# Shifting the tokens on VectorE before GpSimd's product in a fused conditioning and gated feed-forward kernel

**Trace summary.** How to read it: one execution, slowest core, us unless ns; L and a number is a source line. 1 busy time by engine, 2 the same in 40 slices (tenths; PEclk the granted TensorE clock), 3 DMA queues, 4 the chain that set the end, 5 groups by cost and what they waited for, 6 DMA issues and landing times.

```text
span 179.7 us, 4202 instructions
## 1 busy us (share of the span) xinstructions
PE 171.5 (95%) x1139; PEld 157.7 (88%) x1139; DVE 147.1 (82%) x343; ACT 137.0 (76%) x268; POOL 121.1 (67%) x234
## 2 busy tenths in 40 slices
PE   7988998999999999999999999999999999999883
PEld 3557887999999999999999999999999999999763
DVE  2669898979988898889987888888898998777982
ACT  2279678977777778887888788888888888888930
POOL 1665996977777877777777788777777786233440
PEclk9999999999999999999999999999999999999999
DMA  5991121123322222222223223221222211213212
GB/s 170 323 355 64 43 77 33 32 59 88 91 88 88 88 88 67 71 67 63 83 88 88 88 88 88 78 67 62 85 68 81 60 58 58 64 58 114 64 34 88
DMA packets 14990, 15.78 MB, mean 88 GB/s; under 512 B 1665, under 2 KB 13826, under 8 KB 14978
## 3 DMA queue, kind: packets, MB, share of 16 engines
q1 hardware_dynamic: 14978, 15.64, 28.0%
HBM read 11.44 MB, written 4.19 MB: 87 GB/s over the span
## 4 chain that ended last, share of the span: by engine, by line
PE 73%; DVE 8%; ACT 6%; DMA 4%; POOL 3%; issue 3%; SPq 1%; DVEq 0%; POOLq 0%
PE ps_x L476 36%; PE ps_out L520 20%; PE ps_h L458 13%; DMA w_raw<-w 4%; PE ps_turn_g L485 2%; DVE gq L749 2%; DVE w_lo L776 1%; DVE g L668 1%; POOL normw_squared L399 1%; ACT gg L642 1%; POOL powers L421 1%; PE ps_turn_h L466 1%; ACT r L626 1%; ACT rr L629 1%; ACT iqT L587 1%
## 5 line engine op out<-in xcount | busy, mean ns | idle before, releaser
L476 PE MATMUL ps_x<-w_hi,xqT 128*128 128x352 f32 x256 | 83.3, 328 | 0.3 <-DVE g L668 0.2
L476 PE MATMUL ps_x<-w_lo,xqT 128*128 128x352 f32 x256 | 82.1, 322 | 0.0
L476 PEld LDWEIGHTS ps_x<-w_hi,xqT 128*128 128x128 f32 x256 | 48.1, 188 | 1.3 <-issue 0.5
L476 PEld LDWEIGHTS ps_x<-w_lo,xqT 128*128 128x128 f32 x256 | 48.1, 188 | 0.1
L520 PE MATMUL ps_out<-w_hi,iqT 128*128 128x256 f32 x180 | 46.3, 294 | 0.5 <-DVE y L767 0.3
L668 DVE SCALAR_TENSOR_TENSOR g<-ps_x,squares,rr 128x704 f32<-128x704 f32 x31 | 29.5, 950 | 17.9 <-ACT rr L629 17.9
L520 PE MATMUL ps_out<-w_lo,iqT 128*128 128x256 f32 x150 | 36.7, 280 | 0.0
L458 PE MATMUL ps_h<-w2c_sb,zT 128*128 128x256 f32 x128 | 34.2, 391 | 0.7 <-DVE squares L720 0.6
L749 DVE SCALAR_TENSOR_TENSOR gq<-g,powers,normw_rows 128x512 int8<-128x512 f32 x64 | 33.2, 560 | 1.7 <-POOL powers L421 1.6
L520 PEld LDWEIGHTS ps_out<-w_hi,iqT 128*128 128x128 f32 x180 | 33.9, 188 | 0.8 <-issue 0.4
L421 POOL TENSOR_TENSOR powers<-squares,exponents 128x3 f32<-128x3 f32 x32 | 27.8, 870 | 9.7 <-DVE squares L681 7.0
(11 more groups left out here) (78 smaller groups left out, 187.4 us busy)
## 6 DMA issues: line engine op xcount, KB each, us to landing
x_res<-x SPq DMA_DIRECT2D x32, 128.0 KB, 2.1
out<-y SPq DMA_DIRECT2D x32, 128.0 KB, 1.7
xT<-x_turned SPq DMA_DIRECT2D x31, 128.0 KB, 2.2
w_raw<-w SPq DMA_DIRECT2D x4, 352.0 KB, 6.6
w_raw<-w SPq DMA_DIRECT2D x2, 384.0 KB, 6.7
normw_rows<-norm_w SPq DMA_DIRECT2D x1, 352.0 KB, 6.3
head_sb<-head SPq DMA_DIRECT2D x1, 321.0 KB, 2.9
w2c_sb<-w_cond SPq DMA_DIRECT2D x1, 256.0 KB, 2.7
```

What stands on the lines that cost most here:

```text
L476: last = pe.matmul(ps[:, bank, 0:HB], xqT[:, t.j, k, :], w[:, part, bank, k, :], start=(n == 0), stop=(n == len(parts) - 1))
```

**Timings so far.**

| what | before |
|---|---|
| time, median of 3 (lowest to highest) | 181.18 us (180.5 to 183.24) |
| profiled execution: its own time, its span | 181.55 us, 179.7 us |
| TensorE busy (matmul) | 171.5 us, 95% |
| VectorE busy | 147.1 us, 82% |
| ScalarE busy | 137.0 us, 76% |
| GpSimd busy | 121.1 us, 67% |
| GpSimd product by 32 q, L381 | 31 times, mean 666 ns |
| GpSimd sum, L389 | 31 times, mean 923 ns |
| share of TensorE in the chain that ended last | 73% |

**Computes.**

```python
q = relu(cond @ W3 + b3)                     # [128, 256]
v_sum = sum(x, axis=1, keepdims=True)        # over the 32 tokens of a batch
z = (32 * x + v_sum) * q[:, None, :]
h = relu(z @ W2c + b2)                       # 256 -> 256
xq = quantized(h)                            # to 8 bits, a scale per token
x1, x3 = split(xq @ w13.T)                   # 256 -> 2 * 704
gated = square(relu(x1)) * x3
iq = quantized(rmsnorm(gated) * norm_w)
out = x + iq @ w2.T                          # 704 -> 256
```

**Modification.** VectorE, which only summed the tokens, now also replaces each tile's x by 32 x plus the sum, in place, as it did before for the first tile alone. GpSimd waits for that and multiplies once by q. The buffers for 32 q and for the sums times q go, with their semaphores. GpSimd's product no longer waits for the rounding of an earlier tile, but for the shift. The reload of a buffer of x still waits for z of the tile that was in it.

```diff
             def scale_x(t):
                 batches = bass.ds(t.index * PER, PER)
                 if t.first_is(1):
-                    pool.wait_ge(qemb_n_ready, 1)
-                if not t.before(SCALE_AHEAD + DOWN_BEHIND):
-                    done(pool, gq_ready, t.ahead(-SCALE_AHEAD - 1))
-                x_loaded(pool, t)
+                    pool.wait_ge(qemb_ready, 1)
+                done(pool, shifted_ready, t)
                 done(pool, h_ready, t.ahead(-UNROLL))
-                pool.tensor_tensor(zT[:, t.q, :, :, :], xT[:, t.q, :, :, :], qemb_n[:, :, batches].unsqueeze(3).to_broadcast([P, KD, PER, N]),
-                                   ALU.mult).then_inc(xq_ready, 1)
-                done(pool, total_ready, t)
-                pool.tensor_tensor(total_q[:, t.j, :, :], total[:, t.j, :, :], qemb[:, :, batches], ALU.mult).then_inc(total_q_ready, 1)
-                done(pool, xq_ready, t.ahead(-1))
-                done(pool, total_q_ready, t.ahead(-1))
-                if t.first_is(1):
-                    done(pool, zT_ready, t.ahead(-1))
-                pool.tensor_tensor(zT[:, t.q, :, :, :], zT[:, t.q, :, :, :], total_q[:, t.j, :, :].unsqueeze(3).to_broadcast([P, KD, PER, N]),
-                                   ALU.add).then_inc(zT_ready, 1)
-
-            pool.wait_ge(qemb_ready, 1)
-            done(pool, zT_ready, Tile(0, 0))
-            pool.tensor_scalar(qemb_n[:], qemb[:], float(N), None, ALU.mult).then_inc(qemb_n_ready, 1)
+                pool.tensor_tensor(zT[:, t.q, :, :, :], xT[:, t.q, :, :, :], qemb[:, :, batches].unsqueeze(3).to_broadcast([P, KD, PER, N]),
+                                   ALU.mult).then_inc(zT_ready, 1)
...
-            def sum_tokens(t):
+            def shift_tokens(t):
                 x_loaded(dve, t)
                 dve.tensor_reduce(total[:, t.j, :, :], x_of(t), AX.X, ALU.add).then_inc(total_ready, 1)
+                done(dve, total_ready, t)
+                tokens = x_of(t).rearrange("p k b n -> p (k b) n")
+                sums = total[:, t.j, :, :].rearrange("p k b -> p (k b)").unsqueeze(2).to_broadcast([P, KD * PER, N])
+                dve.scalar_tensor_tensor(out=tokens, in0=tokens, scalar=float(N), in1=sums, op0=ALU.mult, op1=ALU.add).then_inc(shifted_ready, 1)
```

More of the change, by code:

```diff
@@ L114, in adaln_ffn_kernel @@
         qemb = sb("qemb", [P, KD, B])
-        qemb_n = sb("qemb_n", [P, KD, B])
         x_res = sb("x_res", [P, 4, D])
@@ L120, in adaln_ffn_kernel @@
         total = sb("total", [P, 2, KD, PER])
-        total_q = sb("total_q", [P, 2, KD, PER])
         zT = sb("zT", [P, UNROLL, KD, PER, N])
@@ L179, in adaln_ffn_kernel @@
         qemb_ready = sem("qemb_ready")
-        qemb_n_ready = sem("qemb_n_ready")
         w13_rounded = [[sem(f"w13_rounded{part}_{bank}") for bank in range(2)] for part in range(PARTS)]
@@ L189, in adaln_ffn_kernel @@
         total_ready = sem("total_ready")
-        total_q_ready = sem("total_q_ready")
-        xq_ready = sem("xq_ready")
         zT_ready = sem("zT_ready")
@@ L816, in live_step @@
                 if s.first_is(0):
-                    sum_tokens(s.ahead(SUM_AHEAD - 1))
+                    shift_tokens(s.ahead(SUM_AHEAD - 1))
                 elif s.ahead(SUM_AHEAD).live:
-                    sum_tokens(s.ahead(SUM_AHEAD))
+                    shift_tokens(s.ahead(SUM_AHEAD))
                 if t.live and not s.first_is(0):
@@ L836, in _ @@
             first = Tile(0, 0)
[L837 to L841, removed]
+            shift_tokens(first)
             for k in range(KD):
@@ L848, in _ @@
             dve.tensor_tensor(zT[:, 0, :, :, :], x_first, qemb[:, :, 0:PER].unsqueeze(3).to_broadcast([P, KD, PER, N]), ALU.mult).then_inc(zT_ready, 1)
-            sum_tokens(first.ahead(1))
+            shift_tokens(first.ahead(1))
             split_up(0, 0)
@@ L853, in _ @@
             split_up(0, 1)
-            sum_tokens(first.ahead(2))
+            shift_tokens(first.ahead(2))
             split_up(1, 0)
@@ L857, in _ @@
             hidden(first.ahead(1))
-            sum_tokens(first.ahead(3))
+            shift_tokens(first.ahead(3))
             run(dve, step)
```

**After the run.** The kernel now needs 0.56% more time.

The changed kernel took 182.61 us, the median of 20 runs (181.22 to 185.06), against 181.4 us for the kernel before in as many. The ratio of the two is 1.0056, with a 95% interval of 1.0032 to 1.0081: about 1 us slower, inside 2%. The profiled execution took 181.75 us with a span of 179.8 us, and is thus one of the faster ones of the changed kernel. In some executions TensorE's granted clock falls near 12 us, to 0.50 between 12 and 14 us in four of the seven traces, and the runs with a mean clock of 0.991 or less took 0.9 to 1.7 us more than the others of their kernel (by the medians), so stretches of the start are compared from VectorE's first gate product on, which lies behind that fall.

A forecast was written before the change was run, and what follows sets the result against it. The prediction took TensorE, at 5.00 us a tile, to bound the steady part. With +0.2 us in the start, no gain from GpSimd's lost work and zero in the last tiles, it forecast 181.4 us, between 180.0 and 183.2 us.

The forecast's parts named there:

- TensorE sets the pace in the steady tiles: Steady part: the chain of waits holds only TensorE's instructions, 5.00 us a tile, and its work is untouched.
- VectorE's added work fits beside it: Steady tiles: one more VectorE instruction of 0.43 us, about 0.5 us with its wait, stays within TensorE's 5.00 us.
- VectorE would need 5.0 us in its worst tile: Steady part, worst tile: VectorE's need put at about 5.13 - 0.29 + 0.5 - 0.35 = 5.0 us, less in the others.
- The tile that the sum started from: Steady tile from 100.62 to 105.75 us, where VectorE idles 0.29 us; the estimate of its need starts at 5.13 us.
- the slow peak search that the prediction took off: In that tile the peak search takes 1.31 us during GpSimd's sum; 0.35 us was subtracted for it.
- The way to a loss that the prediction feared most: Steady tiles: GpSimd's product slows VectorE to 5.15 us, adding 3.8 us over some 25 tiles, 185.0 us; slower by over 2%: 0.08.
- GpSimd's missing sum gives VectorE a third of a microsecond back in the peak search: Steady tiles: without GpSimd's sum and small product, the 1.31 us peak search gets over a third of a microsecond shorter.
- the start loses 0.2 us: Start, chain until 29.37 us: VectorE's extra shifts, less what comes back, leave a balance of +0.2 us.
- a wait for weights: Start: one of VectorE's five extra shifts falls into this wait.
- what the removed GpSimd work gives back: Start: removed GpSimd work and its slowing of VectorE return most of what remains of the shifts' some 2.4 us.
- five added shifts: Start, before 29.37 us: VectorE's extra instructions, some 2.4 us together.
- the steady tiles stay at 5.00 us: Steady part: TensorE's work is untouched, so its 5.00 us a tile remains unless another engine needs more.

**Why the prediction was right about the time and wrong about the start.**

The main cause of the slowdown lies in the first 32 us. There VectorE is on the path, and the change gives it more to do and makes it lose a collision with GpSimd. With the shift on VectorE in the eight tiles behind the first alone the kernel took 1.0095 of the time before (interval 1.0060 to 1.0129); with the shift in the later tiles alone it took 1.0024 (0.9988 to 1.0060), which can't be told from 1. With the change whole, but GpSimd's square of the norm weights held back until VectorE's split of a weight into a high and a low part was done, it took 0.9977 (0.9938 to 1.0015).

- **That TensorE sets the pace in the steady tiles, and that VectorE's added work fits beside it,** was right. The chain of waits holds nothing but TensorE there before and after. The shift took 0.43 us as in the first tile before, and VectorE has 0.40 us free in a tile.
- **That VectorE would need 5.0 us in its worst tile** was too much: it needs 4.56 us of 4.96. The tile that the sum started from held more lost time than the slow peak search that the prediction took off. The tiles that had not collided with GpSimd's sum give the number: 4.90 us from gate product to gate product less 0.83 us idle, and 0.46 us for the shift, makes 4.53 us. The way to a loss that the prediction feared most, that GpSimd's remaining product slows VectorE to 5.15 us a tile, did not come.
- **That GpSimd's missing sum gives VectorE a third of a microsecond back in the peak search** was right: 1.31 us became 0.96 us, and that is what one reads in tiles where the two engines do not meet.
- **That the start loses 0.2 us** is the step that failed. The prediction let a wait for weights and what the removed GpSimd work gives back return nearly all of five added shifts. The start lost 1.38 us up to TensorE's first contraction (its products with w2), and 1.66 us counted from VectorE's first gate product (the one that forms the gated values of the first tile).

  First, a term is missing: VectorE's split of the contracting weight took 2.05 us instead of 1.02 us, because it ran into GpSimd's square of the norm weights. An added shift stands in front of the split and delays it more than the square. In the three traces without that shift the split began 1.25 to 1.42 us after the start of VectorE's sum for the fourth tile, and the square 1.41 us after it; with the shift it was 1.65 us and, where nothing held the square back, 1.52 us. So the square, which had begun 0.16 us behind the split, began 0.13 us ahead of it. Holding the square back brought the split to 0.95 us and the first contraction 1.10 us forward, 0.81 us of it behind the first gate product.

  Second, the return was put too high. Seven shifts and not five stand before the first contraction. The four of them behind the first gate product made VectorE's path 1.56 us longer (from the start of each sum to the start of what follows the shift), and 0.93 us came back: 0.49 us between a gate product and the rounding, where VectorE had waited for a scale from GpSimd, 0.39 us around two peak searches and 0.05 us in the rounding. With 1.03 us for the split that makes the 1.66 us. With the square held back 0.85 us stayed, as the four shifts cost 1.84 us there: the square now met the first of them, which took 0.69 us.
- **That the steady tiles stay at 5.00 us** was wrong in the profiled execution by 0.05 us a tile, 1.16 us in all, which hid most of the start's loss there (its span is 0.1 us longer than before). With the two removed buffers declared again and left idle, the period was 5.01 us and the ratio 1.0067 (1.0031 to 1.0103). The kernel before with those two buffers moved to the end had 4.96 us until 110 us and 5.01 us after it, at 0.9961 (0.9924 to 0.9997). The period thus goes with where the buffers lie, more than with the work that the change moved, but the places do not fix it, and what does is open. The two effects multiply to the ratio measured: the shift in the start alone, 1.0095, times the two buffers moved alone, 0.9961, is 1.0056; that it fits to the last digit is luck, as each has an interval of about 0.0035 either way.

The time forecast, 181.4 us in a range of 180.0 to 183.2 us, held 182.61 us because TensorE's pace bounds everything behind the start. That it was only 1.2 us too low is in part luck: the start lost 1.2 to 1.5 us more than forecast, and shorter tiles, which the prediction did not have, took some of that back, all but 0.1 us of the span in the profiled execution.

The traces show the collision as a matter of who starts first: the instruction that began first kept about its own duration (1.02 us for the split before, 1.36 us for the square after), and the other took 0.72 us (the square, before) or 1.10 us (the split, after) longer than with the two apart. In two further traces, without the shift in the first tiles, the two began within 0.01 us of each other; there the split kept its 0.95 us, and the square took 2.17 us. The Trainium skill, page "SBUF — State Buffer", section "Who interferes with whom", says that VectorE and GpSimd share a pair of ports under an exclusive lock, that a VectorE instruction with two inputs in SBUF contends with a GpSimd instruction that reads SBUF, and that the order of issue decides which of the two is blocked. The split reads two SBUF buffers, and the trace agrees: apart, the two took 0.95 and 1.36 us.

**What to carry to other kernels.**

Where one engine bounds the steady part, a move of work between the others is decided in the start and the end: follow there what the engine with the added work will do later, and which instruction of another engine will then come ahead of one on the path. An instruction that is off the path but collides with one on it can be held back by a wait on that one's end; here this single wait brought the first contraction 1.10 us forward, and the ratio from 1.0056 to 0.9977. Look then at what the held-back instruction meets instead: here it was a shift, which took 0.69 us in place of 0.43 us. And when a change adds or removes a buffer, run it once with the old places kept, before the difference is put down to the work.

**What the runs showed that was not expected.**

TensorE's contraction has two paces at the same granted clock of 1.00. Its 11 products took 1.31 us or 1.35 us a tile, each for many tiles on end, and one execution, of the kernel before with its two buffers declared last, went from the first to the second at 110 us. Its chain of waits in the first pace:

```profile
100.52 1.31 PE ps_out L520 x11
101.83 2.56 PE ps_x L476 x16
```

No wait stands before these products in either pace, and over 25 tiles the two differ by 1.2 us, as much as the change itself. What sets the pace was not found.
